# Quartered key projections in two more blocks, value matmuls among the last scores, and a shorter last norm

### What does this kernel compute?

```python
state = jnp.einsum('blh,hr->blr', x, Ws)
action = jnp.einsum('blh,hr->blr', x, Wa)
q_values = jnp.einsum('bir,bjr->bij', state, action) / SCALE     # causal mask, softmax -> weights
out = jnp.einsum('bij,bjh->bih', weights, x)
attn = jnp.einsum('bih,ho->bio', out, Wo.T) + bo
x = _layernorm(x + attn)
hidden = fwht(jax.nn.silu(x @ W1.T) * (x @ W3.T))
x = _layernorm(x + hidden @ W2.T)
```

### What does the change do?

- `step_order`: blocks 4 and 5 are projected by quarters too. The projections of a step are placed from its very start, not half a piece in. Step 8 gets the first four value groups between its scores and transposes.
- `TAIL` keeps the transposes of tiles 14 and 15 with value groups 4 and 5; groups 0 to 3 have left it.
- `norm`: seven small VectorE operations become five, by scalar_tensor_tensor.
- The last row tile (`mc` 15) is scaled and stored in halves: columns 0 to 1023 on ScalarE and its queue, 1024 to 2047 on VectorE with a store from SyncE's queue.
- The reload of hidden tiles of stage `tt`, spread over the 28 counted pieces of the stage before, starts at piece 7 and no longer waits for the end of the stage before that.

```diff
-    if c <= 3:
+    if c <= 5:
         proj = [("q", q, 0) for q in range(4)]
...
-    for part in (proj, tr, score):
-        at += [((i + 0.5) / len(part), x) for i, x in enumerate(part)]
+    values = [("v", a, 0) for a in range(4)] if c == 8 else []
+    for part, first in ((proj, 0.0), (tr, 0.5), (score, 0.5), (values, 0.5)):
+        at += [((i + first) / len(part), x) for i, x in enumerate(part)]
...
-TAIL = [("t", 14, 0), ("t", 14, 1), ("v", 0), ("v", 1), ("t", 14, 2), ("t", 14, 3), ("v", 2),
-        ("t", 15, 0), ("v", 3), ("t", 15, 1), ("v", 4), ("t", 15, 2), ("t", 15, 3), ("v", 5)]
+TAIL = [("t", 14, 0), ("t", 14, 1), ("v", 4, 0), ("t", 14, 2), ("t", 14, 3), ("t", 15, 0), ("t", 15, 1),
+        ("v", 5, 0), ("t", 15, 2), ("t", 15, 3)]
...
-                own(v.tensor_mul(col(RR), col(R0), col(R0)))
-                after_own()
-                own(v.tensor_mul(col(H), col(RR), col(VPE)))
+                own(v.scalar_tensor_tensor(col(H), col(R0), col(R0), col(VPE), ALU.mult, ALU.mult))
...
-                own(v.tensor_mul(col(MR), mv[:, 2 * m:2 * m + 1], col(RSTD)))
-                after_own()
-                v.tensor_scalar_mul(col(NMR), col(MR), -1.0).then_inc(dv_ln, 1)
+                v.scalar_tensor_tensor(col(NMR), mv[:, 2 * m:2 * m + 1], -1.0, col(RSTD), ALU.mult,
+                                       ALU.mult).then_inc(dv_ln, 1)
...
+            v.wait_ge(dv_ln, 2 * NTILE)
+            z = zb[15 % 4][:, 1024:2048]
+            v.tensor_scalar(z, z, col(RSTD), col(NMR), ALU.mult, ALU.add).then_inc(dv_end, 1)
...
-                s.activation(zb[mc % 4][:], zb[mc % 4][:], AF.Identity, bias=col(NMR),
+                w = 1024 if mc == 15 else D
+                s.activation(zb[mc % 4][:, 0:w], zb[mc % 4][:, 0:w], AF.Identity, bias=col(NMR),
...
-                if tt >= 2:
-                    g.wait_ge(pe_dn, 16 * (tt - 1))
...
-                    g.wait_ge(pe_w2h, 28 * (tt - 1) + 2 * qb + 1)
+                    g.wait_ge(pe_w2h, 28 * (tt - 1) + 7 + 2 * qb)
...
+            s.wait_ge(dv_end, 1)
+            s.dma_start(out=d_out[15 * 128:16 * 128, 1024:2048], in_=zb[15 % 4][:, 1024:2048]).then_inc(st_end, 16)
```

More of the change, by code:

```diff
@@ L32 @@
 FT2 = 512
-MEAN, VPE, SD, R0, RR, H, H2, RSTD, MR, NMR = range(10)
+VPE, SD, R0, H, H2, RSTD, NMR = range(7)
 NPIECE = 64
@@ L196, in build_nc @@
         ld_zb = [sem(f"ld_zb{i}") for i in range(4)]
+        dv_end, st_end = sem("dv_end"), sem("st_end")
         st_out = [sem(f"st_out{i}") for i in range(4)]
@@ L320, in _ @@
                         score(i, j)
-                    else:
[L322 to L325, removed]
+                    elif kind == "t":
+                        transposes(i, j)
+                    else:
+                        values(i)
+            for kind, i, j in TAIL:
+                if kind == "t":
+                    transposes(i, j)
                 else:
-                    values(x[1])
+                    values(i)
             for a in range(6, 64):
@@ L491, in _ @@
                         transposed(i, j)
-            for x in TAIL:
-                if x[0] == "t":
-                    transposed(x[1], x[2])
+                    elif kind == "v":
+                        values(i)
+            for kind, i, j in TAIL:
+                if kind == "t":
+                    transposed(i, j)
                 else:
-                    values(x[1])
+                    values(i)
             v.wait_ge(ac_ex, NTILE)
@@ L710, in _ @@
                 s.wait_ge(dv_ln, x + 1)
-                s.activation(zb[mc % 4][:], zb[mc % 4][:], AF.Identity, bias=col(NMR),
+                w = 1024 if mc == 15 else D
+                s.activation(zb[mc % 4][:, 0:w], zb[mc % 4][:, 0:w], AF.Identity, bias=col(NMR),
                              scale=col(RSTD)).then_inc(ac_n, 1)
                 s.wait_ge(ac_n, x + 1)
-                s.dma_start(out=d_out[mc * 128:(mc + 1) * 128, :], in_=zb[mc % 4][:]).then_inc(st_out[mc % 4], 16)
+                s.dma_start(out=d_out[mc * 128:(mc + 1) * 128, 0:w], in_=zb[mc % 4][:, 0:w]).then_inc(st_out[mc % 4], 16)
         @block.gpsimd
@@ L863, in _ @@
                     s.dma_start(out=hd0[:, x * 4096:(x + 1) * 4096], in_=d_w2p[3, x]).then_inc(ld_w2l, 16)
+            s.wait_ge(dv_end, 1)
+            s.dma_start(out=d_out[15 * 128:16 * 128, 1024:2048], in_=zb[15 % 4][:, 1024:2048]).then_inc(st_end, 16)
+            s.wait_ge(st_end, 16)
             for i in range(4):
```

### Where does the old version spend its time?

How to read it: one execution, slowest core, us unless ns; L and a number is a source line. 1 busy time by engine, 2 the same in 40 slices (tenths; PEclk the granted TensorE clock), 3 DMA queues, 4 the chain that set the end, 5 groups by cost and what they waited for, 6 DMA issues and landing times.

```text
span 3367.0 us, 40382 instructions; the slowest of 8 cores (3365.1 to 3367.0 us)
## 1 busy us (share of the span) xinstructions
PE 3319.9 (99%) x16048; PEld 1544.3 (46%) x16048; DVE 1404.0 (42%) x1781; ACT 446.3 (13%) x552; POOL 222.0 (7%) x303
## 2 busy tenths in 40 slices
PE   6999999999999999999999999999999999999998
PEld 3555544444444444444444444444444444444443
DVE  1510065455555555555555555555540111110202
ACT  1510034411111111111111111111100010100101
POOL 1000033100000000000000000000000000000000
PEclk9999999999999999999999999999999999999999
DMA  9678463244444444444444444444566495684861
GB/s 159 114 114 122 136 177 142 93 86 85 89 90 90 90 89 88 90 90 90 89 86 85 87 87 88 89 86 88 113 199 244 150 312 195 204 288 163 272 215 51
DMA packets 160872, 440.01 MB, mean 131 GB/s; under 512 B 11760, under 2 KB 102000, under 8 KB 131184
## 3 DMA queue, kind: packets, MB, share of 16 engines
q0 software_dynamic: 40560, 186.80, 30.6%
q1 hardware_dynamic: 117824, 233.86, 20.7%
q10 hardware_dynamic: 2304, 16.78, 1.3%
HBM read 489.95 MB, written 98.57 MB: 175 GB/s over the span
## 4 chain that ended last, share of the span: by engine, by line
PE 97%; DMA 2%; issue 0%; DVE 0%; POOL 0%; ACT 0%; DVEq 0%; ACTq 0%; POOLq 0%
PE lower L397 26%; PE lower L384 26%; PE lower L426 13%; PE upper L426 11%; PE lower L306 7%; PE lower L352 7%; DMA xT<-xT 2%; PE upper L442 2%; PE upper L368 2%; PE lower L212 1%; PE upper L273 1%; PE lower L208 1%; PE upper L338 0%; PE upper L288 0%; DVE Praw L468 0%
## 5 line engine op out<-in xcount | busy, mean ns | idle before, releaser
L397 PE MATMUL lower<-y1t,w3b 128*128 128x512 bf16 x4096 | 925.8, 379 | 0.0
L384 PE MATMUL lower<-y1t,w1b 128*128 128x512 bf16 x4096 | 925.8, 379 | 0.0
L567 DVE TENSOR_TENSOR fly<-fly 128x1024 f32<-128x1024 f32 x512 | 614.5, 1221 | 20.0
L397 PEld LDWEIGHTS lower<-y1t,w3b 128*128 128x128 bf16 x4096 | 400.8, 98 | 483.3
L384 PEld LDWEIGHTS lower<-y1t,w1b 128*128 128x128 bf16 x4096 | 400.7, 98 | 482.8
L426 PE MATMUL lower<-w2h,hd 128*128 128x512 bf16 x2048 | 443.3, 379 | 0.0
L426 PE MATMUL upper<-w2h,hd 128*128 128x512 bf16 x1792 | 387.9, 379 | 0.0
L693 ACT ACTIVATE silu<-lower 128x512 bf16<-128x512 f32 x256 | 152.8, 597 | 1572.6 <-PE lower L384 1572.5
L426 PEld LDWEIGHTS lower<-w2h,hd 128*128 128x128 bf16 x2048 | 200.4, 98 | 241.6
L567 DVE TENSOR_TENSOR fly<-upper,fly 128x1024 f32<-128x1024 f32 x128 | 150.8, 1220 | 307.2 <-ACT fly L701 307.2
L596 DVE TENSOR_TENSOR hstg<-silu,lower 128x512 bf16<-128x512 bf16 x192 | 131.7, 686 | 341.0 <-PE lower L397 341.0
(11 more groups left out here) (68 smaller groups left out, 1212.7 us busy)
## 6 DMA issues: line engine op xcount, KB each, us to landing
w2h<-w2p SPq DMA_DIRECT2D x120, 1024.0 KB, 6.2
w1b<-w1tp POOLq DMA_DIRECT2D x64, 512.0 KB, 6.3
w3b<-w3tp POOLq DMA_DIRECT2D x64, 512.0 KB, 7.0
tin<-w2ch POOLq DMA_DIRECT2D x64, 512.0 KB, 9.5
w2p<-tout SPq DMA_DIRECT2D x64, 512.0 KB, 3.5
hid<-hstg SPq DMA_DIRECT2D x192, 128.0 KB, 1.7
hd<-hid POOLq DMA_DIRECT2D x24, 1024.0 KB, 11.3
xT<-xT POOLq DMA_DIRECT2D x32, 512.0 KB, 15.2
```

The lines of the kernel that those rows point to most:

```text
L384: ins = t.matmul(up[n % 2], w1b[hc % 2][:, k * 128:(k + 1) * 128], y1t[:, k * TQ + n * 512:k * TQ + n * 512 + 512], start=(k == 0), stop=( ...
L397: ins = t.matmul(up[2 + n % 2], w3b[hc % 2][:, k * 128:(k + 1) * 128], y1t[:, k * TQ + n * 512:k * TQ + n * 512 + 512], start=(k == 0), st ...
L567: ins = v.tensor_tensor(dst, lo, hi, (ALU.add, ALU.subtract)[op])
```

### How long did it take before?

| | us |
|---|---|
| median time (3 executions, 3368.11 to 3368.6) | 3368.51 |
| the profiled execution: time | 3368.58 |
| its span, slowest core (all cores 3365.1 to 3367.0) | 3367.0 |
| TensorE (PE) busy | 3319.9 (99%) |
| VectorE (DVE) busy | 1404.0 (42%) |
| ScalarE (ACT) busy | 446.3 (13%) |
| granted TensorE clock, mean of the cores | 0.995 to 0.997 |
| chain that ended last: PE 97%, DMA 2% | |

### Faster or slower?

New time over old: 0.9954, so close to no change.

The changed kernel takes 3352.87 us (median of 5 executions, 3352.33 to 3353.27); the kernel before took 3368.51 us beside it. The ratio is 0.9954 with a 95% interval of 0.9936 to 0.9972: 15.6 us less. The changed kernel was not run again beside them, so tenths of a microsecond in these comparisons carry little.

The account below looks back on a forecast made before the run. The prediction took TensorE, busy 99% of the span, as the bound. Its terms, 7 + 1.9 + 1.6 + 3.3 + 2.5 + 1.7 = 18 us, less 1.5 us, gave 3352 us, range 3347 to 3359.

Parts of the forecast that it names:

- block five starts on its first quarter: Key loads: first quarter lands near 75 us, so about 7 us of the 7.75 us wait at the fifth block go.
- slow matmuls behind it: After the fifth block's wait, up to 88 us: matmuls ran slowly, 1.87 us for eight, later 1.04; about 1.9 us gained.
- value groups among the last scores: Last block: about 8 us of value matmuls fill score waits on the VectorE copy; 3.3 us gained there.
- the tail: After the last scores: 2.6 us wait and slow group go, new short waits near 1.9 us come; net 2.5 us.
- projections at the start of a step: Projections placed first hide five waits for the projected keys, 2.0 us, of which 1.6 us counted.
- The deduction without a counterpart: 1.5 us taken off the summed gain, as the new order asks for early quarters before they land.
- The end: Last chain loses two operations of 0.27 us each and half of the 2.09 us ScalarE pass; 1.7 us.
- hidden tiles' reloads: Reload of hidden tiles: no TensorE wait on it before, so moving it gains nothing.
- way to a slower kernel: Later blocks' loads come late and moved hidden reloads are unfinished, waits of some 10 us each: 3375 us; slower 0.02.

### Why was the prediction right, and where its sum was not?

The forecast was 3352 us; 3352.87 us was measured. The direction, the place and the main cause hold, but that the total came out within 1 us is partly luck: errors of opposite sign met.

**The main cause: block five starts on its first quarter.** The forecast counted 7 us of wait in front of block five (`c` 4) and 1.9 us of slow matmuls behind it, 8.9 us. In the trace the gain goes from some 0.2 us at the last mask of step 3 to 10.1 us at that of step 4, the placement of the projections included; in the mean of the eight cores step 4 shrank, from mask to mask, from 24.6 to 15.1 us. With blocks five and six projected in halves again, and all else of the change kept, the kernel took 3360.93 us, 8.1 us more: that is over half of the 15.6 us gained. The loads themselves became no faster. They ran back to back at about 170 GB/s before and after; TensorE only begins with what has landed. The forecast did not take the two blocks apart: with only block six back in halves it took 3358.34 us, since block six then waits 5.10 us for its last quarter. Had block five alone been changed, the wait would have moved one block on.

**The step mis-sized most: value groups among the last scores.** The forecast put 3.3 us on step 8 and a net 2.5 us on the tail; the terms that it named for the tail (2.6 us of wait and 1.4 us of a slow group gone, 1.9 us of new waits) give only 2.1 us. By lengths in the two traces, with the moved value matmuls taken off (1.08, 1.09, 2.81 and 2.81 us from start to next start, 7.79 us), step 8 shrank from mask to mask from 14.21 to 11.95 us, a gain of 2.3 us that holds 0.4 us of a wait for the projected keys; the tail, from that mask to the seventh value group, from 17.1 us (169.68 to 194.55 us, less 7.79) to 15.7 us (164.11 to 179.79 us), a gain of 1.4 us. That is 3.7 us for 5.8 us. With these value groups back in the old tail the kernel took 3355.47 us, only 2.6 us more: the 2.58 us wait came back on all eight cores, but the value group behind it ran slowly on three of them, where in the kernel before it did on all eight (4.66 and 2.97 us for the same 16 matmuls). That would account for the 1.1 us between the two sizes, but no run separates it. The reason in step 8: the forecast held that any value matmul fills a wait of a score. But only two score buffers stand ready, so VectorE works them off and runs dry (1.76 and 2.21 us idle) during a group of 2.8 us, and is late again after it. With the same groups cut into pieces of four key tiles the kernel took 3350.87 us, 2.0 us less than the changed kernel, and the score waits of step 8 fell from 1.1 us to none. The Trainium skill's page "Perfetto Trace Analysis", section "Optimization Strategy", advises interleaving stretches whose busiest engine differs; this trace agrees, with the number above for how coarse an interleaving gives part of it away. In the tail the forecast counted 1.9 us of new short waits; named waits are 2.3 us (1.37 us of it in front of the first values of the fourth query quarter, as foreseen), and the rest of the tail's 15.7 us, beside 12.5 us of matmuls at full pace, is 0.8 us in gaps that no wait names.

**The step sized too small: projections at the start of a step.** The forecast gave 1.6 us, for the named waits for projected keys. With the old placement put back, the kernel took 3355.39 us, 2.5 us more. The forecast read the price off the kernel before, where block six goes in halves and no score waits in its step. With block six in quarters and the old placement, two score waits of 0.69 us stand in that step, in place of one of 0.21 us; with nothing but blocks five and six by quarters, in the kernel before, they stand there too. So the placement also takes away waits that the quarters bring.

**The deduction without a counterpart.** 1.5 us were taken off because the new order asks for early quarters before they land. Step 3 ended no later (75.4 us, before 75.6 us), and after block five no block waits over 0.29 us for a load on the profiled core, or over 0.79 us on any. This deduction, with the placement sized too small, made up for the 2 to 3 us too many on the values.

**The end.** The forecast was 1.7 us, the trace shows 1.34 us after the last matmul: 0.46 us from two operations fewer, 0.85 us from half a row on ScalarE. It was sized a little high: its stated terms, two operations of 0.27 us and half of 2.09 us, add up to 1.6 us, and half of the columns take 1.24 us there, not half of 2.09. VectorE scales its half in 0.81 us. The Trainium skill's page "VectorE: DVE Perf Modes", section "Mode 2×_2P — use both read ports for one tensor", says that an fp32 tensor_scalar out of SBUF runs at twice the rate of an fp32 tensor_tensor; this case agrees in direction only: a 128x1024 fp32 TENSOR_TENSOR takes 1.22 us on the page of the profile, 1.5 times the 0.81 us and not twice.

**What was rightly put at nothing.** The hidden tiles' reloads were moved, and 2942.88 us lie between the start of the output projection and the end of the last matmul before and after alike. The forecast's way to a slower kernel, late loads for later blocks or unfinished reloads, did not occur beyond waits of 0.79 us.

Undone one by one or, for the end, read from the trace, the parts are 8.1 us (blocks five and six), 2.6 us (values), 2.5 us (placement) and 1.3 us (end), 14.5 us in all; 15.6 us were measured. The 1.1 us between them is what the two ways of sizing the values differ by, 3.7 and 2.6 us; beyond that nothing shows parts that depend strongly on each other.

### What carries over to other kernels?

Where a load comes in parts and its consumer waits for all of them, let it work by parts as they land; and look at the next consumer of the same queue, which takes over the wait unless it works by parts too. When filling waits of one engine with other work, cut the filler no longer than the buffers between the engines last: two score buffers against fillers of 2.8 us left 2.0 us lying. Price a part of a change in the kernel that the other parts leave: the placement of the projections was worth 2.5 us and not 1.6 us, as it also hides waits that the quarters bring.

### What did the runs show of the hardware?

A wait costs TensorE more than its length where the clock falls with it. After a wait of 6.86 us (with blocks five and six in halves again) and one of 5.10 us (with only block six in halves) the granted clock was 0.50, its lower level of 1.2 GHz, in the next 2.6 us and 5.4 us of work, and eight matmuls took 1.86 and 1.87 us instead of 1.04. At most 5.4 us after the wait it was 1.00 again, the level of 2.4 GHz. A wait of 2.58 us, for a copy by ScalarE in the tail of the kernel before (the first two rows below), also had 0.50 behind it, and the value group there was slow on all eight cores; the same wait slowed seven cores with the quarters alone put into the kernel before and three with the value groups put back. After the 1.37 us wait at the end of the changed kernel's tail (the last two rows) it stayed at 1.00:

```profile
173.60:176.00 2.40, 0.00 (x0) 1.00 1.27 345
176.10:179.00 2.90, 2.90 (x12) 0.50 0.86 136
...
178.50:179.70 1.20, 0.00 (x0) 1.00 0.83 150
179.80:181.00 1.20, 1.20 (x6) 1.00 1.01 191
```

(Windows of TensorE, before and after; columns as above.) The Trainium skill's page "TensorE: Matmul & The Clock Gate", section "HAM oscillation — how this bites in real kernels", tells of TensorE falling to the slow level in waits for DMA; the waits of 5 to 8 us here agree. So a wait that is to stay is cheaper short. What decides whether a wait of 2.58 us lowers the clock, and whether more short ones in a row would, was not tried.
